# A Perceiver block on one core: layer norms that take their root on ACT and their reciprocal on DVE, in place of POOL's power

## Chip, cores and metric

The kernel runs on one core of one Trainium2 chip. The metric is the device time of one execution in microseconds (us); lower is better. PE is the matrix engine (TensorE), DVE the vector engine (VectorE), ACT the activation engine (ScalarE), POOL is GpSimd, and SP issues the DMAs (SyncE).

## The reference

64 latent vectors of 128 numbers pass through six sublayers. Two of them attend over a context of 6272 rows (one head; sixteen heads), two are self-attentions, two are mixtures of experts. A layer norm stands ahead of or behind nearly every one. Its form is always the same; one place applies it twice in a row, and the last one has four experts per half side by side and another epsilon.

```python
def _layernorm(x, axis=-1, eps=1e-05):
    m = jnp.mean(x, axis=axis, keepdims=True)
    v = jnp.var(x, axis=axis, keepdims=True)
    return (x - m) / jnp.sqrt(v + eps)
...
        x1 = _layer_norm(x + attn_out, ln1_w, ln1_b)
...
        return _layer_norm(x1 + moe_out, ln2_w, ln2_b)
```

## The kernel before, in words

There is no loop over tiles of the output: the state is one tile of 64x128, and the program is one long sequence in which every engine has its own queue, written out by hand, with semaphores between them. Steps of DVE and PE are counted in the lists `STEPS`, and `after(name)` is a wait for such a step. The order of the work is the order in which each engine's block of code issues it; nothing is scheduled by a program.

The stages by time of the profile are: context load, its transposition and the first cross-attention (0 to 40 us); the self-attention of layer 0 (40 to 52 us); the first mixture of experts with its own attention (52 to 76 us); the sixteen-head cross-attention, four pairs of blocks of 128 query rows over the whole context (80 to 249 us); the linear attention of layer 1 (249 to 262 us); the last mixture of experts (262 us to the end).

There are nine norms, numbered as in the code. Norms 0 to 7 work on a 64x128 tile: `moments` (L413, L414) leaves mean and variance in `mv[:, i]`, POOL's `inverse_root` (L819, L820) adds epsilon and raises the sum to the power -0.5 (`halfpow`), and DVE applies the result: `normed` at L418 (norm 0 to `xn1`, 1 to `xn2`, 2 to `xf`, 5 to `xn4`, 6 to `xn5`, 7 to `xt6`), L577 for norm 3 (`y3`), L608 for norm 4 (`x3`). Norm 1 has its own two lines on POOL (L844, L845), as two norms are folded into one. The last norm, called 6e here, works on 128x4 variances (L791, epsilon L794, power L887 on POOL, use L800, L801).

PE doesn't wait idle for a norm: between its last useful product and the transposition of the normed tile, the code issues a fixed number of filler products, `busy(n, bank)`, whose results nobody reads (their line in the trace is L1024, which is also the line of all products issued through the helper `one`, with tiles `ctxT_hi, ident`). The counts around the norms are `busy(8, 5)` for norm 1, `busy(1, 0)` for norm 2, `busy(2, 4)` for norm 3, `busy(18, 3)` for norms 4 and 5 together, `busy(6, 1)` and `busy(2, 1)` for norm 6, `busy(8, 7)` for norm 7 and `busy(5, 7)` for norm 6e.

Weights of the sixteen heads are folded on the side: PE multiplies them pair by pair (`fold4`) into the banks 6 and 7 in turn, and ACT copies each result out (`fold_copy`, L920), sixteen copies numbered 0 to 15 between 43 and 68 us. PE may start fold h only when copy h-2 has been made. The order of the two queues here is

```python
            fold_copy(3, 4, 5, 6, 7, 8, 9)
            act.wait_ge(*after("xfT_ps"))
```

on ACT, and on PE, after the product that ends the self-attention and feeds norm 2 (`o2_ps`, L1184):

```python
            fold4(7, 8, 9)
            ...
            busy(1, 0)
            pe.wait_ge(*after("xf"))
```

ACT computes exponentials, Copy and Identity, and Gelu in the last stage. It loads its tables three times: at the start, ahead of Gelu (L1008) and ahead of the exponential behind it (L1016).

Of the kernel before, what the change touches and what calls it, by code (L numbers as in the profile page):

```python
# [16 lines left out]
PAIRS = GROUPS // 2  # L17
# [90 lines left out]
def build(nc, t, out):  # L108
# [5 lines left out]
    with ExitStack() as ctx:  # L114
# [81 lines left out]
        halfpow = sb("halfpow", [128, 4])  # L196
# [7 lines left out]
        tiny = sb("tiny", [64, 16])  # L204
        xb1 = sb("xb1", [64, D])
# [195 lines left out]
        def _(dve):  # L401
# [19 lines left out]
            v.memset(halfpow[:], -0.5).then_inc(step("halfpow"), 1)  # L421
# [14 lines left out]
            dve.wait_ge(sig("rstd0"), 1)  # L436
# [66 lines left out]
            dve.wait_ge(sig("rstd1"), 1)  # L503
# [34 lines left out]
            dve.wait_ge(sig("rstd2"), 1)  # L538
# [37 lines left out]
            dve.wait_ge(sig("rstd3"), 1)  # L576
# [29 lines left out]
            dve.wait_ge(sig("rstd4"), 1)  # L606
# [6 lines left out]
            dve.wait_ge(sig("rstd5"), 1)  # L613
# [117 lines left out]
            dve.wait_ge(sig("rstd6"), 1)  # L731
# [32 lines left out]
            dve.wait_ge(sig("rstd7"), 1)  # L764
# [29 lines left out]
            v.tensor_scalar(ve6[:, 0, :], mv6[:, :, 1], 1e-6, None, ALU.add).then_inc(step("ve6"), 1)  # L794
# [4 lines left out]
            dve.wait_ge(sig("rstd6e"), 1)  # L799
# [7 lines left out]
        def _(pool):  # L807
# [34 lines left out]
            pool.wait_ge(*after("mv1"))  # L842

            own(g.tensor_scalar(tiny[:, 1:2], mv[:, 1, 1:2], 1.0 + 1e-5, 1e-10, ALU.mult, ALU.add))  # L844
            g.tensor_tensor(tiny[:, 7:8], tiny[:, 1:2], halfpow[0:64, 0:1], ALU.pow).then_inc(sig("rstd1"), 1)  # L845

            pool.wait_ge(*after("mv2"))
            inverse_root(tiny[:, 9:10], tiny[:, 8:9], mv[:, 2, 1:2], 1e-5, "rstd2")
# [762 lines left out]
```

## Time and profile before

| what | us |
|---|---|
| three timed runs | 281.26, 283.1, 283.66 (median 283.1) |
| the profiled execution | 282.5 |
| its span in the trace | 280.7, so 1.8 lie around the span |
| mean granted clock of PE | 0.988 of full speed |
| busy PE, DVE, ACT, POOL | 262.0, 189.9, 143.7, 139.4 |

All times of rows are counted from the start of the span. A row of the timeline gives start, duration, engine, line and tiles, and in square brackets how long the engine had been idle and what ended that. A row of the chain gives the pieces of the path that ended last, in order of time. Durations of PE's products are modelled and overlap by a few hundredths with what follows.

### The profile page before, as it was taken

The numbers are of one execution on the slowest core, as the hardware profiler recorded it, in microseconds if no ns is written. First come the engines' busy times: TensorE is split into PE (matmuls) and PEld (weight loads), VectorE is DVE, ScalarE is ACT, GpSimd is POOL, SyncE is SP. The second block draws the span as 40 slices with busy tenths as digits, with TensorE's granted clock in tenths as the row PEclk, the third lists the DMA queues.
The fourth block names the chain that finished last, engine by engine and source line by source line (L and its number), as shares of the span: only waits on it lengthen the run. The fifth ranks groups of instructions, "written<-read, shape, count | busy, mean of one in ns | idle before, by whom it ended". The sixth has DMA issues, their size and how long they took to land.

```text
span 280.7 us, 7646 instructions
## 1 busy us (share of the span) xinstructions
PE 262.0 (93%) x3292; PEld 211.4 (75%) x3292; DVE 189.9 (68%) x417; ACT 143.7 (51%) x287; POOL 139.4 (50%) x94
## 2 busy tenths in 40 slices
PE   2999979889998799999999999999999999989994
PEld 2664856555466489999999998999998999954492
DVE  4497534543438898878968888968889864453334
ACT  1693614231136566765765665766566767722030
POOL 1494940203123557666765765766775757801102
PEclk9999999999899799999999999999999999999999
DMA  5669970000000000000000000000000000000000
GB/s 169 252 198 330 411 210 4 0 0 0 2 0 0 2 2 4 0 4 2 2 2 2 2 4 0 2 2 4 2 2 2 0 2 2 4 2 0 0 4 5
DMA packets 4092, 11.48 MB, mean 41 GB/s; under 512 B 901, under 2 KB 1429, under 8 KB 3802
## 3 DMA queue, kind: packets, MB, share of 16 engines
q1 hardware_dynamic: 4058, 10.99, 11.7%
q8 instruction: 26, 0.43, 0.7%
q14 instruction: 8, 0.07, 0.1%
HBM read 10.95 MB, written 0.03 MB: 39 GB/s over the span
## 4 chain that ended last, share of the span: by engine, by line
PE 83%; DVE 7%; ACT 3%; issue 2%; POOL 1%; DMA 1%; SPq 1%; POOLq 0%; ACTq 0%; DVEq 0%
PE bank L1024 12%; PE bank L1360 8%; PE bank L1345 8%; PE bank L1347 8%; PE bank L1319 7%; PE bank L1321 7%; PE bank L1320 7%; PE bank L1277 7%; PE bank L1055 2%; PE bank L1375 1%; PE bank L1480 1%; DVE ctxT_lo L460 1%; DVE cm L471 1%; DMA rows<-in_rows 1%; PE bank L1101 1%
## 5 line engine op out<-in xcount | busy, mean ns | idle before, releaser
L873 POOL TENSOR_TENSOR prob<-prob 128x1024 f16<-128x1024 f32 (+1 forms) x50 | 102.1, 2045 | 53.4 <-ACT prob L974 53.4
L973 ACT ACTIVATE prob<-bank 128x512 f16<-128x512 f32 (+1 forms) x100 | 59.2, 592 | 55.4 <-DVE bank L655 54.5
L655 DVE TENSOR_TENSOR bank<-bank,shift 128x512 f32<-128x512 f32 x96 | 66.3, 698 | 25.2 <-PE bank L1321 24.0
L1319 PE MATMUL bank<-qk_hi,ctxT_hi 128*128 128x128 f16 x388 | 69.9, 220 | 0.8 <-ACT acc L961 0.8
L1321 PE MATMUL bank<-qk_hi,ctxT_lo 128*128 128x128 f16 x388 | 69.9, 220 | 0.0
L1320 PE MATMUL bank<-qk_lo,ctxT_hi 128*128 128x128 f16 x388 | 69.9, 219 | 0.0
L621 DVE TENSOR_REDUCE cm<-bank 128x1 f32<-128x512 f32 (+1 forms) x96 | 58.9, 648 | 4.6 <-PE bank L1277 4.4
L974 ACT ACTIVATE prob<-bank 128x512 f32<-128x512 f32 (+1 forms) x100 | 59.5, 595 | 0.0
L1345 PE MATMUL bank<-ctx_hi,prob 128*128 128x129 f16 x392 | 50.6, 222 | 1.7 <-ACT prob L974 1.7
L1347 PE MATMUL bank<-ctx_lo,prob 128*128 128x128 f16 x392 | 50.6, 221 | 0.0
L1347 PEld LDWEIGHTS bank<-ctx_lo,prob 128*128 128x128 f16 x392 | 38.7, 99 | 4.5
L1320 PEld LDWEIGHTS bank<-qk_lo,ctxT_hi 128*128 128x128 f16 x388 | 37.9, 98 | 4.8 <-issue 0.2
L1345 PEld LDWEIGHTS bank<-ctx_hi,prob 128*128 128x128 f16 x392 | 38.6, 99 | 2.3 <-issue 1.8
L1319 PEld LDWEIGHTS bank<-qk_hi,ctxT_hi 128*128 128x128 f16 x388 | 38.0, 98 | 1.6 <-ACT acc L961 1.0
L1321 PEld LDWEIGHTS bank<-qk_hi,ctxT_lo 128*128 128x128 f16 x388 | 37.9, 98 | 0.0
L1277 PE MATMUL bank<-ctxT_hi,qk_hi 128*128 128x512 f16 (+1 forms) x96 | 35.5, 372 | 0.5 <-DVE cm L621 0.4
L1360 PE MATMUL bank<-ctx_hi,prob 128*128 128x129 f16 x392 | 31.3, 220 | 0.0
L1024 PE MATMUL bank<-ctxT_hi,ident 128*128 128x512 f16 x99 | 27.2, 388 | 0.0
L819 POOL TENSOR_SCALAR tiny<-mv 64x1 f32<-64x1 f32 x7 | 1.7, 238 | 49.7 <-DVE mv L414 49.7
L1360 PEld LDWEIGHTS bank<-ctx_hi,prob 128*128 128x128 f16 x392 | 24.9, 98 | 0.5
L1024 PEld LDWEIGHTS bank<-ctxT_hi,ident 128*128 128x128 f16 x99 | 7.9, 98 | 11.7 <-issue 5.4
L1024 PE MATMUL bank<-w 64*128 64x128 f32 (+1 forms) x68 | 10.0, 308 | 6.2 <-DMA rows<-in_rows 5.3
(327 smaller groups left out, 347.3 us busy)
## 6 DMA issues: line engine op xcount, KB each, us to landing
ctx<-in_ctx SPq DMA_DIRECT2D x4, 512.0 KB, 3.7
w<-in_w SPq DMA_DIRECT2D x2, 1024.0 KB
w<-in_ctx SPq DMA_DIRECT2D x2, 512.0 KB, 6.5
w<-in_w SPq DMA_DIRECT2D x3, 256.0 KB, 10.5
const<-in_const SPq DMA_DIRECT2D x1, 643.0 KB, 4.5
wv<-in_L_attn_Wv SPq DMA_DIRECT2D x1, 512.0 KB, 6.7
ew<-in_ew SPq DMA_DIRECT2D x1, 512.0 KB
w<-in_wq4t SPq DMA_DIRECT2D x1, 512.0 KB, 7.7
```

The lines of the kernel that those rows point to most:

```text
L621: v.reduce_max(dst, bank[6 + n % 2][:, 0:width], AX).then_inc(sig("strip_max"), 1)
L655: v.tensor_tensor(o, o, over(shift4[:, g % 4, :], 4), ALU.add).then_inc(sig("shifted4"), 1)
L873: g.tensor_tensor(pl4[:, s, 0:width], P[:, s, 0:width], ph4[:, s, 0:width], ALU.subtract).then_inc(sig("prob4_lo"), 1)
L973: a.activation(ph4[:, s, at], bank[2 * s + j][:, 0:width], ACT.Exp, scale=SOFT)
L974: a.activation(P[:, s, at], bank[2 * s + j][:, 0:width], ACT.Exp, scale=SOFT).then_inc(sig("prob4"), 1)
L1024: return mm(o, lhsT, rhs, start=True, stop=True)
L1319: mm(o, ctxT_hi[:, tile, :], qk_hi[:, at], start=(i == 0), stop=False)
L1320: mm(o, ctxT_hi[:, tile, :], qk_lo[:, at], start=False, stop=False)
L1321: ins = mm(o, ctxT_lo[:, tile, :], qk_hi[:, at], start=False, stop=(i == len(tiles) - 1))
L1345: mm(o[:, 0:D + 1], ph4[:, s, a:a + 128], ctx_hi1[:, tile, 0:D + 1], start=(kind == "block" and b == 0 and g % 2 == 0 and i == 0), stop=False)
L1347: ins = mm(o[:, 0:D], ph4[:, s, a:a + 128], ctx_lo[:, tile, :], start=False, stop=False)
L1360: ins = mm(sums4(p)[:, t, 0:D + 1], pl4[:, s, a:a + 128], ctx_hi1[:, tile, 0:D + 1], start=False, stop=(kind == "rest" and i == len(todo) ...
```

## The change

Every root is moved from POOL to ACT as a Sqrt activation with epsilon as its bias, and DVE takes the reciprocal of its result just ahead of the line that uses it. Sqrt is in another table than Exp and Gelu, so `preload_act_table` is written ahead of each group of functions: before there were three table loads, now there are seventeen. POOL loses all its power and epsilon instructions, and DVE loses the epsilon addition of norm 6e (L794). POOL's sums `x3b` and `x4b` wait for `x3` and for the last part of `x4`. No line of the PE block changes.

```diff
-            def inverse_root(dst, tmp, var, eps, name):
-                own(g.tensor_scalar(tmp, var, eps, None, ALU.add))
-                g.tensor_tensor(dst, tmp, halfpow[0:64, 0:1], ALU.pow).then_inc(sig(name), 1)
...
+            def root(i, scale=1.0, e=0):
+                act.wait_ge(*after(f"mv{i}"))
+                a.activation(roots[:, i:i + 1], mv[:, i, 1:2], ACT.Sqrt, bias=eps[0:64, e:e + 1], scale=scale).then_inc(
+                    sig(f"root{i}"), 1)
+            a.preload_act_table(ACT.Sqrt)
+            act.wait_ge(*after("eps"))
+            root(0)
...
+            a.preload_act_table(ACT.Exp)
             SOFT = 1.0 / (ROOT * UP)
...
             a.activation(gate5[:, 0:1], col("stdp"), ACT.Exp, scale=-1.0).then_inc(sig("gate5"), 1)
+            a.preload_act_table(ACT.Sqrt)
...
+            root(1, 1.0 + 1e-5, 1)
+            a.preload_act_table(ACT.Exp)
             fold_copy(0)
...
-            fold_copy(3, 4, 5, 6, 7, 8, 9)
+            fold_copy(3, 4)
+            a.preload_act_table(ACT.Sqrt)
+            fold_copy(5, 6)
+            root(2)
+            fold_copy(7, 8, 9)
...
             ins.then_inc(sig("q3"), 1)
+            a.preload_act_table(ACT.Exp)
             fold_copy(11, 12)
...
-            fold_copy(13, 14, 15)
+            fold_copy(13, 14)
+            a.preload_act_table(ACT.Sqrt)
+            root(3)
+            a.preload_act_table(ACT.Exp)
+            fold_copy(15)
...
             a.activation(eg3[:], lg3[:], ACT.Exp, bias=neg3[:, 0:1], accum_out=sum3[:, 0:1]).then_inc(sig("eg3"), 1)
+            a.preload_act_table(ACT.Sqrt)
             act.wait_ge(*after("exp3_ps"))
             a.activation(exp3, bank[0][:, :].rearrange("p (e f) -> p e f", e=4), ACT.Copy).then_inc(sig("exp3"), 1)
+            root(4)
+            root(5)
+            a.preload_act_table(ACT.Exp)
...
                 exponentials(n)
+            a.preload_act_table(ACT.Sqrt)
             turned_copy(PAIRS - 1)
+            root(6)
+            a.preload_act_table(ACT.Exp)
...
+            a.preload_act_table(ACT.Sqrt)
+            root(7)
             a.preload_act_table(ACT.Gelu)
...
             a.activation(d6[:, 1:2], d6[:, 0:1], ACT.Exp).then_inc(sig("e6"), 1)
+            a.preload_act_table(ACT.Sqrt)
+            act.wait_ge(*after("mv6e"))
+            a.activation(ve6[:, 0, :], mv6[:, :, 1], ACT.Sqrt, bias=eps[:, 2:3]).then_inc(sig("root6e"), 1)
```

On DVE each of the eight norms gets the same edit, and norm 6e one of its own:

```diff
-            dve.wait_ge(sig("rstd7"), 1)
+            dve.wait_ge(sig("root7"), 1)
+            own(v.reciprocal(tiny[:, 5:6], roots[:, 7:8]))
             normed(xt6[:], x5[:], 7, tiny[:, 5:6], "xt6")
...
-            v.tensor_scalar(ve6[:, 0, :], mv6[:, :, 1], 1e-6, None, ALU.add).then_inc(step("ve6"), 1)
             for e in range(4):
                 ins = v.scalar_tensor_tensor(o6b[:, e, :], zv[:, e, :], mv6[:, e, 0:1],
...
-            dve.wait_ge(sig("rstd6e"), 1)
+            dve.wait_ge(sig("root6e"), 1)
+            own(v.reciprocal(ve6[:, 1, :], ve6[:, 0, :]))
             own(v.tensor_tensor(w4_6[:, 2, :], ve6[:, 1, :], w4_6[:, 1, :], ALU.mult))
```

How the queues stand around norm 2. First ACT before, from the exponential of the self-attention to the copy of the transposed `xf`; rows that write `big` are the fold copies 3 to 9, then 10:

```order
L933 ACTIVATE ctx32<-ctx32 128x256
L920 ACTIVATE big<-bank7 128x2x128
L920 ACTIVATE big<-bank6 128x2x128
L920 ACTIVATE big<-bank7 128x2x128
L920 ACTIVATE big<-bank6 128x2x128
L920 ACTIVATE big<-bank7 128x2x128
L920 ACTIVATE big<-bank6 128x2x128
L920 ACTIVATE big<-bank7 128x2x128
L938 ACTIVATE xfT<-bank1 128x128
```

Seven copies stand in a row with nothing between them. The same stretch of ACT now, where `roots<-mv` is the Sqrt:

```order
L930 ACTIVATE ctx32<-ctx32 128x256
L915 ACTIVATE big<-bank7 128x2x128
L915 ACTIVATE big<-bank6 128x2x128
L932 ACT_TABLE_LOAD
L915 ACTIVATE big<-bank7 128x2x128
L915 ACTIVATE big<-bank6 128x2x128
L882 ACTIVATE roots<-mv,eps 64x1
L915 ACTIVATE big<-bank7 128x2x128
L915 ACTIVATE big<-bank6 128x2x128
L915 ACTIVATE big<-bank7 128x2x128
L939 ACTIVATE xfT<-bank1 128x128
```

A table load stands ahead of copies 5 and 6, and the Sqrt with its wait for `mv2` stands ahead of copies 7, 8 and 9. DVE at norm 6e before, from the moments of the four experts on; `ve6` is variance plus epsilon, the `w4` of the third row is the product `o6b`, that of the fifth is `wf6`:

```order
L791 BN_AGGR mv6<-st6 128x2 x4
L794 TENSOR_SCALAR ve6<-mv6 128x4
L796 SCALAR_TENSOR_TENSOR w4<-bank5,mv6,lng6 128x128 x4
L800 TENSOR_TENSOR w4_6<-ve6,w4_6 128x4
L801 TENSOR_TENSOR w4<-const,w4_6 128x256
```

And DVE at the same place now:

```order
L802 BN_AGGR mv6<-st6 128x2 x4
L806 SCALAR_TENSOR_TENSOR w4<-bank5,mv6,lng6 128x128 x4
L810 RECIPROCAL ve6<-ve6 128x4
L811 TENSOR_TENSOR w4_6<-ve6,w4_6 128x4
L812 TENSOR_TENSOR w4<-const,w4_6 128x256
```

The addition ahead of the four products is gone, and a reciprocal stands behind them.

## Rows read from the trace of the kernel before

**Rows 1.** Chain that ended last, stretches around the norms: start, us, what.
```profile
52.65 0.39 ACT big L920
53.09 0.71 PE bank L1024 x4
...
68.38 0.54 PE bank L1024 x2
...
75.69 3.99 PE bank L1024 x18
...
253.18 1.91 PE bank L1440 x4
...
263.72 0.57 POOL tiny L820
```

**Rows 2.** Timeline at norm 7.
```profile
262.42 1.90 PE L1024 MATMUL bank<-ctxT_hi,ident 128*128 128x512 f16 x8
...
263.16 0.17 DVE L414 BATCH_NORM_AGGREGATE mv<-stat 64x2 f32<-64x6 f32 x1
...
264.32 0.34 DVE L418 TENSOR_SCALAR xt<-x,mv,tiny 64x128 f32<-64x128 f32 x1 [0.98 <-POOL tiny L820]
```

**Rows 3.** Groups by line and form: busy us, mean ns, idle before.
```profile
L928 ACT ACTIVATE Q<-bank,bqh,const 128x64 f32<-128x64 f32 x2 | 0.7, 401 | 0.3 <-PE bank L1024 0.3
...
L492 DVE RECIPROCAL rden<-bank 64x1 f32<-64x1 f32 x1 | 0.2, 160 | 0.8 <-PE bank L1129 0.8
```

**Rows 4.** Timeline, end of ACT's work: the last table load and the exponential.
```profile
270.26 1.28 ACT L1016 ACT_TABLE_LOAD   x1
...
271.56 0.20 ACT L1016 ACTIVATE d<-d 128x1 f32<-128x1 f32 x1
...
271.86 0.15 DVE L777 TENSOR_SCALAR d<-d 128x1 f32<-128x1 f32 x1 [0.50 <-ACT d L1016]
```

**Rows 5.** Timeline at norm 1.
```profile
40.44 1.90 PE L1024 MATMUL bank<-ctxT_hi,ident 128*128 128x512 f16 x8
...
42.17 0.34 DVE L418 TENSOR_SCALAR xn<-x,mv,tiny 64x128 f32<-64x128 f32 x1 [0.51 <-POOL tiny L845]
42.56 0.13 PEld L1153 LDWEIGHTS bank<-const,xn 64*128 64x128 f32 x1 [0.71 <-DVE xn L418]
```

**Rows 6.** Timeline at norm 2.
```profile
52.65 0.17 DVE L414 BATCH_NORM_AGGREGATE mv<-stat 64x2 f32<-64x6 f32 x1
```

**Rows 7.** Timeline: DVE's results of norms 3, 5 and 6.
```profile
68.52 0.34 DVE L577 SCALAR_TENSOR_TENSOR y<-za,tiny,wide 64x128 f32<-64x128 f32 x1 [0.83 <-POOL tiny L820]
...
79.13 0.47 DVE L418 TENSOR_SCALAR xn<-x,mv,tiny 64x128 f32<-64x128 f32 x1 [0.99 <-POOL tiny L820]
...
253.07 0.47 DVE L418 TENSOR_SCALAR xn<-x,mv,tiny 64x128 f32<-64x128 f32 x1 [0.46 <-POOL tiny L820]
```

**Rows 8.** Timeline at norm 6e.
```profile
275.14 1.12 DVE L796 SCALAR_TENSOR_TENSOR w<-bank,mv,lng 128x128 f32<-128x128 f32 x4
...
275.71 1.25 PE L1024 MATMUL bank<-ctxT_hi,ident 128*128 128x512 f16 x5
...
276.38 0.16 DVE L800 TENSOR_TENSOR w<-ve,w 128x4 f32<-128x4 f32 x1
```

**Rows 9.** Timeline of ACT: the room ahead of three instructions, in square brackets.
```profile
43.37 0.38 ACT L920 ACTIVATE big<-bank 128x256 f32<-128x256 f32 x1 [5.68 <-PE bank L1024]
...
60.59 0.66 ACT L920 ACTIVATE big<-bank 128x256 f32<-128x256 f32 x2 [1.94 <-PE bank L1024]
...
73.60 0.60 ACT L952 ACTIVATE prob<-bank 128x512 f32<-128x512 f32 x1 [1.90 <-PE bank L1245]
```

**Rows 10.** One window: us, busy by engine, then PE's granted clock, DMA share, GB/s.
```profile
71.00:72.00 1.00, 1.00 (x2) 0.34 (x2) 0.86 (x7) 0.39 (x2) 0.00 (x0) 0.50 0.00 0
```

**Rows 11.** Timeline of PE: the same kind of product at two clocks.
```profile
58.79 1.12 PE L1208 MATMUL bank<-prob,Q 128*128 128x512 f32 x2 [0.24 <-DVE prob L552]
...
70.52 2.05 PE L1244 MATMUL bank<-ew,y3T 128*128 128x512 f32 x2
```

More of the change, by code:

```diff
@@ L195, in build @@
         up16 = sb("up16", [128, 128], f16)
-        halfpow = sb("halfpow", [128, 4])
+        eps = sb("eps", [128, 3])
         block = ctx.enter_context(nc.Block())
@@ L204, in build @@
         tiny = sb("tiny", [64, 16])
+        roots = sb("roots", [64, 8])
         xb1 = sb("xb1", [64, D])
@@ L418, in normed @@
                 v.tensor_scalar(dst, src, mv[:, s, 0:1], scale, ALU.subtract, ALU.mult).then_inc(step(name), 1)
-            v.memset(halfpow[:], -0.5).then_inc(step("halfpow"), 1)
+            v.memset(eps[:, 0:1], 1e-5)
+            v.memset(eps[:, 1:2], 1e-10)
+            v.memset(eps[:, 2:3], 1e-6).then_inc(step("eps"), 1)
             v.memset(ones[:], 1.0).then_inc(step("ones"), 1)
@@ L435, in _ @@
             v.tensor_copy(bvrep[:], col("L0_xattn_bv").broadcast_to([128, 64])).then_inc(step("bvrep"), 1)
-            dve.wait_ge(sig("rstd0"), 1)
+            dve.wait_ge(sig("root0"), 1)
+            own(v.reciprocal(tiny[:, 0:1], roots[:, 0:1]))
             normed(xn[:], x0[:], 0, tiny[:, 0:1], "xn1")
@@ L502, in _ @@
             own(v.tensor_copy(V3[:, :, 8], k("pair3")))
-            dve.wait_ge(sig("rstd1"), 1)
+            dve.wait_ge(sig("root1"), 1)
+            own(v.reciprocal(tiny[:, 7:8], roots[:, 1:2]))
             normed(xn[:], x1[:], 1, tiny[:, 7:8], "xn2")
@@ L537, in _ @@
             dve.wait_ge(sig("w3_loaded"), 80)
-            dve.wait_ge(sig("rstd2"), 1)
+            dve.wait_ge(sig("root2"), 1)
+            own(v.reciprocal(tiny[:, 9:10], roots[:, 2:3]))
             normed(xf[:], x2[:], 2, tiny[:, 9:10], "xf")
@@ L575, in _ @@
                                        ALU.subtract, ALU.mult))
-            dve.wait_ge(sig("rstd3"), 1)
+            dve.wait_ge(sig("root3"), 1)
+            own(v.reciprocal(tiny[:, 11:12], roots[:, 3:4]))
             v.scalar_tensor_tensor(y3[:], za3[:], tiny[:, 11:12], spread("L0_ffn_ln1_b"),
@@ L605, in _ @@
                                        ALU.subtract, ALU.mult))
-            dve.wait_ge(sig("rstd4"), 1)
+            dve.wait_ge(sig("root4"), 1)
+            own(v.reciprocal(tiny[:, 13:14], roots[:, 4:5]))
             dve.wait_ge(sig("x2b"), 1)
@@ L612, in _ @@
             moments(x3[:], 5, "mv5")
-            dve.wait_ge(sig("rstd5"), 1)
+            dve.wait_ge(sig("root5"), 1)
+            own(v.reciprocal(tiny[:, 15:16], roots[:, 5:6]))
             normed(xn[:], x3[:], 5, tiny[:, 15:16], "xn4")
@@ L730, in _ @@
             v.tensor_scalar(wo5[:], w5[:, 3, :], gate5[:, 2:3], None, ALU.mult).then_inc(step("wo5"), 1)
-            dve.wait_ge(sig("rstd6"), 1)
+            dve.wait_ge(sig("root6"), 1)
+            own(v.reciprocal(tiny[:, 3:4], roots[:, 6:7]))
             normed(xn[:], x4[:], 6, tiny[:, 3:4], "xn5")
@@ L840, in _ @@
                         sig("acc1"), 1)
[L842 to L848, printed above, removed]
             pool.wait_ge(sig("w3_loaded"), 80)
@@ L852, in _ @@
             g.tensor_tensor(x2b[:], x2[:], spread("L0_ffn_ln2_b"), ALU.add).then_inc(sig("x2b"), 1)
[L853 to L854 removed]
             pool.wait_ge(sig("fold4_ps"), H4)
             g.memset(hz6[:], 0.0).then_inc(sig("hz6_zero"), 1)
[L857 to L861 removed]
+            pool.wait_ge(*after("x3"))
             g.tensor_tensor(x3b[:], x3[:], spread("L1_xattn_proj_b"), ALU.add).then_inc(sig("x3b"), 1)
@@ L874, in _ @@
                     sig("prob4_lo"), 1)
-            pool.wait_ge(*after("mv6"))
-            inverse_root(tiny[:, 3:4], tiny[:, 2:3], mv[:, 6, 1:2], 1e-5, "rstd6")
+            pool.wait_ge(sig("x4_part"), PAIRS)
             g.tensor_tensor(x4b[:], x4[:], spread("L1_attn_bo"), ALU.add).then_inc(sig("x4b"), 1)
-            pool.wait_ge(*after("mv7"))
-            inverse_root(tiny[:, 5:6], tiny[:, 4:5], mv[:, 7, 1:2], 1e-5, "rstd7")
             pool.wait_ge(sig("w6_loaded"), 16 * 9)
@@ L885, in _ @@
                             ALU.mult).then_inc(sig("wb6"), 1)
-            pool.wait_ge(*after("ve6"))
-            g.tensor_tensor(ve6[:, 1, :], ve6[:, 0, :], halfpow[:, 0:4], ALU.pow).then_inc(sig("rstd6e"), 1)
         @block.scalar
```

9 lines of the change are left out of this document (removed), and 4 rows, old and new, of the table STEPS.

## The prediction

> **What bounds the kernel now.** I read the chain that ended last first, at the norms [rows 1]. The reader is to see which engine stands on it there. It is POOL at norm 7 (263.72), but PE's own queue ahead of norm 3 (two fillers at 68.38), ahead of norms 4 and 5 (eighteen fillers, 3.99 us from 75.69) and at norm 6 (the bias products from 253.18), and at norm 2 it is an ACT copy (52.65) and then PE (53.09). So a shorter root can only be worth something where DVE's result comes later than the end of PE's queue. Second I read the timeline at each norm, for the distance between those two ends [rows 2, 5 to 8]. Third came the timeline of ACT, for the room that the table loads have [rows 4, 9], and last PE's granted clock by windows [rows 10, 11].
>
> **The path that is replaced.** At norm 7 the moments end at 263.16 + 0.17 = 263.33 and the normalisation starts at 264.32, which is 0.99 us for POOL's two instructions and the hand-overs on both sides [rows 2]. The new path is a hand-over to ACT, a Sqrt, a hand-over to DVE, a reciprocal and DVE's wait for itself. The reciprocal of a 64x1 tile takes 0.16 [rows 3]. No Sqrt runs in this kernel. From below it is bounded by the exponential of one column with constant scale, 0.20 [rows 4], and from above by the 64-column Identity whose bias and scale both come from tiles, 0.40 [rows 3]; I take the middle, 0.30, since one operand comes from a tile here. ACT to DVE took 0.10 in the last stage, from 271.56 + 0.20 to 271.86 [rows 4]; I take the same for DVE to ACT and 0.04 for DVE's wait for itself, which is a guess. That makes 0.10 + 0.30 + 0.10 + 0.16 + 0.04 = 0.70, so the norm's result comes 0.29 us earlier. With the Sqrt's two ends and 0.1 either way for the hand-overs it is 0.1 to 0.5.
>
> **Norm by norm, on the path.**
> Norm 7: the eight fillers end at 262.42 + 1.90 = 264.32, and `xt6` is ready at 264.32 + 0.34 = 264.66 [rows 2]. With 0.29 less it is ready at 264.37, still behind the fillers. All 0.29 count, and at most 0.34 could. Term: -0.29.
> Norm 1: the fillers end at 42.34 and PE starts the transposition at 42.56 [rows 5]. Only these 0.22 can be gained, and 0.29 is more. Term: -0.22, from 0 to -0.22.
> Norm 3: `y3` is ready at 68.52 + 0.34 = 68.86 [rows 7], the two fillers end at 68.38 + 0.54 = 68.92 [rows 1]. PE is last already. Term: 0, at most -0.1, as ends of products are modelled.
> Norms 4 and 5: both together save 0.58 on DVE, but `xn4` is ready at 79.13 + 0.47 = 79.60 [rows 7] and the eighteen fillers, a number that isn't changed, end at 75.69 + 3.99 = 79.68 [rows 1]. Term: 0, at most -0.1.
> Norm 6: `xn5` is ready at 253.54 [rows 7] while PE works on its bias products until 255.09 and two fillers behind them [rows 1]. Term: 0.
> Norm 0: DVE waits for the first weights there, long after the root; the added reciprocal of 0.16 stands ahead of work that waits for PE. Term: 0, at most +0.2.
> Norm 6e: the four products end at 275.14 + 1.12 = 276.26, and the use of the root starts at 276.38, right behind POOL's power [rows 8]. Now POOL is out of it, but the reciprocal stands in DVE's queue behind the four products. 276.26 + 0.16 + 0.04 is 276.46, 0.08 later than before; the removed epsilon addition ahead of the products gives about as much back. The fillers there end at 275.71 + 1.25 = 276.96, so an earlier result has little to win. Term: 0, from -0.1 to +0.1.
>
> **Norm 2 is where the change costs.** PE has fold 9 behind copy 7 (a fold waits for the copy two before it). In the chain copy 7 starts at 52.65 and PE's fold at 53.09, and from there PE runs on without a gap [rows 1]. The normed tile isn't what it waits for. Now `root(2)` stands ahead of copy 7, and it waits for the moments, which end at 52.65 + 0.17 = 52.82 [rows 6]. So ACT, the engine of the waiting instruction, holds copies 7, 8 and 9 behind it, and PE waits for copy 7. The copy comes 52.82 - 52.65 = 0.17 later for the wait and 0.30 for the Sqrt: 0.47. The hand-over adds up to 0.1, and two activations in a row overlap by about as much, so I keep 0.45. Everything behind it on PE moves by that. Term: +0.45, from +0.2 (a short Sqrt, some slack that I don't see) to +0.7. Nothing less than zero is possible here, because PE's queue is the later one.
>
> **Table loads.** Fourteen are added, each 1.28 us of ACT. All that a load precedes was waited for by ACT before; the room in square brackets is 5.68 ahead of copy 0 (shared now with the Sqrt of norm 1, which leaves 43.37 - 41.5 = 1.9 us), 1.94 ahead of copies 11 and 12, and 1.90 ahead of the experts' copy at 73.60 [rows 9]. These are the three smallest ones on which PE depends soon; 1.28 fits into each with at least 0.6 to spare. The load ahead of copies 5 and 6 moves these by half a us, and PE needs them only after the sixteen products of the self-attention's output. The load behind the last Gelu was there before. Term: 0. If that cover were gone each load would show in full. The instruction behind a load starts 0.02 after its end, 270.26 + 1.28 = 271.54 against 271.56 [rows 4].
> The Trainium skill (ScalarE: Activation LUTs, What ACT_TABLE_LOAD costs) says that a switch costs the load of about 1283 ns and a drain of about 1380 ns besides, some 2.66 us; that speaks against this change. The trace agrees with the load and shows no drain behind or ahead of it at 270.26. By the page's figure the three places would be late by 0.7 to 0.8 us each.
>
> **POOL and DVE.** POOL loses sixteen small instructions and two of its sums move forward; nothing on the path waits for it afterwards. DVE gains eight reciprocals that are counted above.
>
> **Sum.** -0.29 - 0.22 + 0.45 = -0.06 us, so about 282.4 against the 282.5 of the profiled execution. The median of the runs shown is 283.1, 0.6 above it, by which the result would be 283.0. I put the forecast between the two: 282.7.
>
> **The clock is larger than all of these.** In 71 to 72 us PE was granted 0.50 of its speed [rows 10], the 1.2 GHz level, after a stretch in which it was busy with small products; a pair of products that takes 1.12 at full clock took 2.05 [rows 11]. The mean of the span is 0.988, so 0.012 x 280.7 = 3.4 us of full clock were lost; the page's line of the clock shows two slices below nine tenths that stand out, so about 1.7 us each. The runs shown differ by 2.4 us, which would fit one such stretch more or less.
>
> **Rivals.**
> (a) Slower: one stretch of half clock more. Place: norm 2. PE waits there for copy 7 already, and the change adds 0.45 us to the wait. From the point where this tips the chip's grant down, the products behind run at half speed. For it: the clock fell in this part of the program already, and most small waits are here. Against: PE's wait stays below a microsecond, and the clock held through longer ones. Price 1.7: 284.4.
> (b) Faster: the stretch at 71 us goes away, as the products ahead of it shift by half a us against the chip's grant. For it: the spread of the runs. Against: nothing in the change makes PE busier there. 281.0.
> (c) A switch of tables holds ACT for twice the row, 2.57 us. Then copies 11 and 12 come 2.57 - 1.94 = 0.63 late, the copy at 73.60 0.67, and behind norm 1 the copy 0 and the query copies about 0.4 for PE: +1.7, so 284.4. Against it stands the 0.02 behind the load [rows 4]. This is the skill's rule for the drain as a mechanism of this kernel.
> (d) The gains come in full, that is, PE's fillers don't bound and each of eight norms gives 0.29: 2.3 less, 280.4. Against: norms 3, 5 and 6 in rows 1 and 7.
>
> **Chances.** Forecast 0.57; (a) 0.12, (b) 0.12, (c) 0.08, (d) 0.04; something else 0.07, on either side. The forecast's own range is 282.0 to 283.5: the terms' bounds together are -0.7 to +0.8. The range for 8 in 10 goes to the other cases on both sides: 280.9 to 284.5. A measurement of this kernel tells about 1% from no change, which is 280.3 and 285.9. None of the cases reaches these by itself, only two together or the unnamed ones: faster 0.07, within 1% 0.85, slower 0.08.
>
> **What would show it.** The time from the moments to the normalisation at norm 7 should fall from 0.99 to about 0.7, and PE's transposition of `xt6` come 0.3 behind DVE's moments earlier. At norm 2 ACT should show the Sqrt ahead of copy 7, and PE's wait for that copy grow by 0.45. At norms 3, 5 and 6 PE's transpositions should stand right behind their fillers, with DVE's result waiting. No activation behind a load should start late. I am wrong if PE waits for ACT where it didn't before (beyond norm 2), if a Sqrt takes over 0.4, or if the number of half-clock stretches differs; in the last case the arithmetic above may hold and the time still miss.

## The result, and the profile after

| | runs | us, median | lowest to highest | ratio to before, with its interval |
|---|---|---|---|---|
| before | 4 | 282.87 | 281.26 to 283.66 | |
| changed | 4 | 291.12 | 290.45 to 292.62 | 1.0307 (1.0242 to 1.0371) |
| changed, again | 12 | 285.72 | 281.21 to 293.87 | 0.9994 (0.9939 to 1.005) |
| changed, a third time | 12 | 284.81 | 281.62 to 297.02 | 0.9999 (0.9944 to 1.0054) |

The first comparison says 3% slower; two later ones, with three times the runs, say no difference. (A ratio leaves out runs over 1.5% above the fastest of the same kernel beside it, which left out none of the first four runs of the changed kernel, all at a low clock of 0.941 to 0.958; the medians here, and all counts by clock below, use every run.) Three things have to be explained: the 8 us of the first comparison, the spread, and what the change does beneath it.

The page of the changed kernel's first profiled execution (290.45 us, span 288.7), head and clock line:

```profile
span 288.7 us, 7662 instructions
...
PEclk9999999755589979999999999999999999999999
```

Three slices in a row stand at five tenths. The kernel before had only short dips, of which [rows 10] shows one. Windows of the same execution (columns as in [rows 10]):

```profile
53.00:54.00 1.00, 1.00 (x5) 0.59 (x4) 0.93 (x3) 0.38 (x1) 0.72 (x2) 0.99 0.00 0
54.00:55.00 1.00, 1.00 (x3) 0.15 (x1) 0.19 (x1) 0.00 (x0) 0.00 (x0) 0.50 0.00 0
...
80.00:81.00 1.00, 1.00 (x3) 0.48 (x2) 0.86 (x5) 0.98 (x2) 0.00 (x0) 0.50 0.00 0
81.00:82.00 1.00, 1.00 (x3) 0.09 (x2) 0.84 (x3) 0.33 (x1) 0.00 (x0) 0.86 0.00 0
```

From 54.0 to 81.3 us PE is granted half its clock, the 1.2 GHz level. With one more short stretch, 3.4 us at 101.8, that is 30.7 us; before it was 6.8 (3.4 at 69.3, 3.4 at 93.2). Where the extra time lies can be read from DVE's results: from `x2` (input of norm 2) to the end of the mixture of experts and the transposed `xn4` it takes 37.43 us (50.95 to 88.38), before 27.95 (52.01 to 79.96). That is 9.48 more. The stretch from `xn4` through the sixteen heads to `x4` is the same (171.33, 171.28). The start gives 1.15 us back (38.71 to DVE's reciprocal `rden`, against 39.86), in a stage of loads and transpositions that moves by as much between executions of one and the same kernel (38.71, 40.01 and 39.92 in the three profiles of the changed one).

What stands ahead of the fall is what the prediction had looked at. Timeline of the changed kernel at norm 2, ACT and PE:

```profile
51.59 0.17 DVE L415 BATCH_NORM_AGGREGATE mv<-stat 64x2 f32<-64x6 f32 x1
51.79 0.29 ACT L882 ACTIVATE roots<-mv,eps 64x1 f32<-64x1 f32 x1 [2.36 <-DVE mv L415]
51.99 0.63 ACT L915 ACTIVATE big<-bank 128x256 f32<-128x256 f32 x2
...
52.41 0.71 PE L1042 MATMUL bank<-w 64*128 64x128 f32 x4 [0.84 <-ACT big L915]
53.05 0.48 PE L1209 MATMUL bank<-rows,ones 1*128 1x128 f32 x2
```

PE's fold 9 has waited 0.84 us for copy 7, which stands behind the Sqrt. The kernel before has 0.46 there, in PE's timeline:

```profile
53.09 0.71 PE L1024 MATMUL bank<-w 64*128 64x128 f32 x4 [0.46 <-ACT big L920]
```

In the changed kernel the clock falls 1.6 us behind the start of that fold (52.41, 54.0). So the first theory was **W**: this longer wait tips the clock (rival (a) of the prediction, at a higher price). Its rival: the length of half-clock stretches varies by itself from run to run, in both kernels, and the first comparison drew four good runs of one and four bad ones of the other.

### The profile page after: what moved, and what is told of

It reads as the page before. It is cut to its first block, busy times and chain, and to the rows that moved or that the text cites. A ratio compares the mean times of both kernels' runs of the same rounds, so it can differ in the third digit from the quotient of the medians.

```text
span 288.7 us, 7662 instructions
## 1 busy us (share of the span) xinstructions
PE 270.7 (94%) x3292; PEld 215.7 (75%) x3292; DVE 191.9 (66%) x427; ACT 162.8 (56%) x309; POOL 131.9 (46%) x77
## 4 chain that ended last, share of the span: by engine, by line
PE 85%; ACT 7%; DVE 4%; issue 2%; DMA 1%; SPq 1%; POOLq 0%; DVEq 0%; ACTq 0%
PE bank L1042 16%; PE bank L1378 8%; PE bank L1363 8%; PE bank L1365 7%; PE bank L1337 7%; PE bank L1339 7%; PE bank L1338 7%; PE bank L1295 7%; ACT ctxT_hi L896 2%; ACT ctx_hi L891 2%; PE bank L1393 1%; PE bank L1498 1%; DMA rows<-in_rows 1%; PE bank L1119 1%; ACT ctx L1001 1%
## 5 line engine op out<-in xcount | busy, mean ns | idle before, releaser
L1337 PE MATMUL bank<-qk_hi,ctxT_hi 128*128 128x128 f16 x388 | 69.9, 219 | 0.8 <-ACT acc L971 0.8
L1339 PE MATMUL bank<-qk_hi,ctxT_lo 128*128 128x128 f16 x388 | 69.9, 220 | 0.0
L1338 PE MATMUL bank<-qk_lo,ctxT_hi 128*128 128x128 f16 x388 | 69.9, 219 | 0.0
L1042 PE MATMUL bank<-ctxT_hi,ident 128*128 128x512 f16 x99 | 30.0, 418 | 0.0
L1042 PE MATMUL bank<-w 64*128 64x128 f32 (+1 forms) x68 | 12.6, 364 | 6.7 <-DMA rows<-in_rows 5.4
L1042 PEld LDWEIGHTS bank<-w 64*128 64x128 f32 (+1 forms) x68 | 9.5, 244 | 10.1 <-DMA rows<-in_rows 5.4
```

Source lines behind the costliest of these rows:

```text
L1042: return mm(o, lhsT, rhs, start=True, stop=True)
L1337: mm(o, ctxT_hi[:, tile, :], qk_hi[:, at], start=(i == 0), stop=False)
L1338: mm(o, ctxT_hi[:, tile, :], qk_lo[:, at], start=False, stop=False)
L1339: ins = mm(o, ctxT_lo[:, tile, :], qk_hi[:, at], start=False, stop=(i == len(tiles) - 1))
```

## The same change without the clock

The third profile of the changed kernel has the same span (280.7) and mean clock (0.988) as that of before, and its stretches in the same places (69.9 and 93.8), so the two can be laid side by side. Each number is the distance between the starts of two DVE instructions:

| stretch | before | changed | difference | forecast |
|---|---|---|---|---|
| `rden` to moments of norm 1 | 1.05 | 1.47 | +0.42 | none |
| moments of norm 1 to its use | 1.26 | 0.93 | -0.33 | -0.22 for PE |
| `x2` to the transposed `xf` behind norm 2 | 4.96 | 5.34 | +0.38 | +0.45 |
| `z` to the transposed `y3`, norm 3 | 2.72 | 2.65 | -0.07 | 0 |
| `zb` to the transposed `xn4`, norms 4, 5 | 3.69 | 3.66 | -0.03 | 0 |
| `x4` to the transposed `xn5`, norm 6 | 4.63 | 4.63 | 0 | 0 |
| `x5` to the copy of the router's logits, norm 7 | 7.53 | 7.09 | -0.44 | -0.29 |
| last statistics to the last sum, norm 6e | 4.46 | 4.39 | -0.07 | 0 |

With +0.14 of small differences in the stretches between, the sum is zero: the spans are equal. The forecast was -0.06. Two of the places, in the timeline of the changed kernel's third profile. Norm 7, DVE and ACT:

```profile
262.92 1.90 PE L1042 MATMUL bank<-ctxT_hi,ident 128*128 128x512 f16 x8
...
263.66 0.17 DVE L415 BATCH_NORM_AGGREGATE mv<-stat 64x2 f32<-64x6 f32 x1
263.87 0.29 ACT L882 ACTIVATE roots<-mv,eps 64x1 f32<-64x1 f32 x1 [4.36 <-DVE mv L415]
264.18 1.28 ACT L1023 ACT_TABLE_LOAD   x1
264.20 0.15 DVE L775 RECIPROCAL tiny<-roots 64x1 f32<-64x1 f32 x1 [0.36 <-ACT roots L882]
264.39 0.34 DVE L419 TENSOR_SCALAR xt<-x,mv,tiny 64x128 f32<-64x128 f32 x1
264.78 0.13 PEld L1489 LDWEIGHTS bank<-const,xt 64*128 64x128 f32 x1 [0.46 <-DVE xt L419]
```

From the end of the moments (263.83) to the use it takes 0.56, against 0.99 in [rows 2]. The parts are the Sqrt 0.29, the reciprocal 0.15 and three hand-overs of 0.04; the prediction had 0.30, 0.16 and 0.24 for these. PE now starts at 264.78, where its fillers end by the model (264.82). And norm 1, DVE and the weight load of PE:

```profile
39.92 0.16 DVE L496 RECIPROCAL rden<-bank 64x1 f32<-64x1 f32 x1 [0.80 <-PE bank L1147]
...
40.69 0.34 DVE L498 SCALAR_TENSOR_TENSOR x<-bank,rden,xb 64x128 f32<-64x128 f32 x1 [0.61 <-PE bank L1042]
...
42.13 0.15 DVE L508 RECIPROCAL tiny<-roots 64x1 f32<-64x1 f32 x1
42.32 0.34 DVE L419 TENSOR_SCALAR xn<-x,mv,tiny 64x128 f32<-64x128 f32 x1
42.71 0.14 PEld L1171 LDWEIGHTS bank<-const,xn 64*128 64x128 f32 x1 [0.80 <-DVE xn L419]
```

The root's path behind the moments is shorter here too, but DVE's `x` starts 0.61 us behind the reciprocal. The chain of the same profile shows that nothing recorded holds it: PE's last product for it ended 0.5 earlier.

```profile
39.89 0.29 PE bank L1042 x2
40.22 0.47 issue
40.69 0.35 DVE x L498
```

Before, with the same two instructions, that idle time is 0.19. So norm 1 loses 0.42 ahead of the moments and gains 0.33 behind them. This is taken up in the third group of experiments.

## Experiments

In the expectations W is the theory of the wait, and W' the same narrowed, by which a longer wait only makes long stretches likelier; the other letters are rivals by which the fall of the clock doesn't hang on it. All kernels of this part compute the whole reference. Runs differ by their clock more than by anything else, so beside the median stand two figures. "Good" is the number of runs with a mean granted clock of 0.976 or more, "bad" that below 0.96. The **intercept** compares kernels at equal clock: over all runs of all kernels the time fits an intercept of each kernel plus 0.80 x (1 - mean clock) x span, with a remainder of 0.64 us; each +- is one standard error. It is 280.02 (+-0.08, 127 runs) for the kernel before and 279.81 (+-0.14, 28 runs) for the changed one, 0.21 +-0.16 less. The four runs of the first comparison by themselves have 279.4 +-0.3: with the clock taken out nothing is left of the 8 us.

**First group: is it the wait at norm 2?** e1 puts the Sqrt behind copy 8, so that PE's wait is as before:

```diff
-            root(2)
-            fold_copy(7, 8, 9)
+            fold_copy(7, 8)
+            root(2)
+            fold_copy(9)
```

> The changed kernel with one edit: ACT takes copies 7 and 8 first and the Sqrt of norm 2 behind them, so PE waits for copy 7 as long as in the kernel before (about 0.46 us). Theory W (PE's wait of 0.84 us ahead of fold 9 tips the clock to half, and the products behind it hold it there until 81 us): the stretch at half clock from 54 us is gone, at most the 3.4 us stretch near 70 is left, and the time is 282 to 283, about 8.5 less than the changed kernel. Rival T (not this wait but the sum of the other edits, the table loads or the shifted phase of the program, brings the clock down): 290 to 292 as before the edit.

e2 takes the kernel before and adds the wait alone, with one activation of a 64x1 tile behind it:

```diff
-            fold_copy(3, 4, 5, 6, 7, 8, 9)
+            fold_copy(3, 4, 5, 6)
+            act.wait_ge(*after("mv2"))
+            a.activation(spare[:, 0:1], mv[:, 2, 1:2], ACT.Identity, bias=mv[:, 2, 0:1], scale=1.0).then_inc(
+                sig("spare"), 1)
+            fold_copy(7, 8, 9)
```

> The kernel before, POOL's roots and its three table loads kept, with one Identity activation on a 64x1 tile that waits for the moments of norm 2 and stands ahead of copy 7; nobody uses its result. It gives PE the longer wait and nothing else of the change. Theory W: PE's wait grows from 0.46 to about 0.85, the clock falls behind it and the time is 288 to 292. Rival T: only the 0.4 us of the wait, 283.3.

e3 keeps the change and fills PE's wait with two fillers:

```diff
-            fold4(7, 8, 9)
+            fold4(7, 8)
+            busy(2, 0)
+            fold4(9)
```

> The changed kernel with two more filler products (0.43 us) on PE between fold 8 and fold 9, inside the wait for copy 7; the order on ACT is as in the changed kernel. Theory W: PE's idle time there falls from 0.84 to about 0.4, the clock stays up and the time is about 282.5, although the wait for copy 7 is as long. Rival T: 291. A second rival, that the delay of copy 7 itself costs the time and not the clock: 291.

e4 keeps the change but leaves norm 2 on POOL, with the queues of ACT as before there and two table loads fewer.

> The changed kernel with norm 2 alone back on POOL's power and without its Sqrt load and the Exp load behind it (15 loads are left). Theory W: no longer wait, 282 to 283. Rival T (the other seven norms and their loads do it): 290 or more. Between them would mean that both take part.

| | runs | median | lowest to highest | good, bad | intercept | ratio |
|---|---|---|---|---|---|---|
| e1 | 10 | 282.87 | 279.65 to 292.68 | 7, 1 | 279.0 +-0.21 | 0.9953 (0.9885 to 1.0021) |
| e2 | 4 | 290.43 | 283.27 to 299.91 | 1, 2 | 280.09 +-0.33 | |
| e3 | 10 | 283.57 | 281.09 to 290.77 | 6, 1 | 279.90 +-0.21 | 0.9918 (0.9848 to 0.9988) |
| e4 | 4 | 286.35 | 280.02 to 293.35 | 2, 2 | 278.75 +-0.33 | |

The medians of e1, e2 and e3 follow W at first sight: low without the longer wait or with fillers in it, high with it. That of e4 (286.35, no longer wait) doesn't, and neither do the single runs. The kernel before itself ran between 282.4 and 299.7 us beside this group (21 runs, median 287.25) and between 280.9 and 300.0 over all 127 runs beside this group and the later ones, and e4 ran at 293.35 once. In the slowest profile, that of e2 (299.9 us, clock 0.92), the fall isn't behind copy 7 at all. PE's timeline and the windows of e2:

```profile
49.92 1.98 PE L1189 MATMUL bank<-acc,const 64*64 64x128 f32 x9 [0.68 <-DVE acc L530]
```

```profile
48.00:50.00 2.00, 1.32 (x18) 1.09 (x18) 1.30 (x4) 1.04 (x3) 0.00 (x0) 1.00 0.06 12
50.00:52.00 2.00, 2.00 (x11) 2.00 (x12) 0.47 (x1) 0.00 (x0) 0.00 (x0) 0.54 0.00 0
```

The clock falls at 50.2, behind the 0.68 us that PE waits for DVE's `acc`, a wait of both kernels, and ahead of the moments of norm 2 and of everything that e2 had added. W as first put falls: such a stretch comes without the longer wait. What e2's longer wait does can't be seen in its profile, as PE at half clock comes so late that it waits for copy 7 no longer than in the kernel before:

```profile
55.02 1.22 PE L1029 MATMUL bank<-w 64*128 64x128 f32 x4 [0.46 <-ACT big L921]
```

**Second group: the odds.** c1 and c2 are the changed kernel, run twelve times each.

> The changed kernel itself, unedited, run in turn with the kernel before. In the four runs so far its clock was 0.941 to 0.958 and its time 290 to 293; the kernel before ranged over 282 to 300 in the runs that stood beside the first experiments, with a clock of 0.92 to 0.988, and runs of equal clock took equal time. Theory W' (the change makes stretches at half clock more likely, by the longer wait at norm 2): median 288 to 292, and at least 2 us above the kernel before in the same job. Rival L (the clock varies by itself from run to run in both kernels, and the first comparison drew four good runs for the one and four bad ones for the other): the medians agree within 1.5 us and both kernels show runs at 282 and at 290.

> The changed kernel once more, for the count of runs by clock. So far 6 of its 16 runs had a clock of 0.976 or more, and of the kernel before 31 of 54 (four of them known by their time alone). Theory L: the share of the changed kernel comes near to one half, and at equal clock its runs are 0 to 0.6 us below those of the kernel before (282.7 at 0.988, 284.6 at 0.982). Theory W': its share stays at a third or less while the kernel before in this job has a half.

Times against mean clock, medians at the commonest values, of the kernel before (the 127 runs beside all experiments) and of the changed one (28 runs, the first four with them):

| mean clock | before: us (runs) | changed: us (runs) |
|---|---|---|
| 0.994 | 281.59 (8) | 281.21 (1) |
| 0.988 | 282.77 (30) | 282.5 (5) |
| 0.982 | 284.44 (23) | 284.16 (6) |
| 0.97 | 287.05 (18) | 286.8 (3) |
| below 0.96 | 26 runs, up to 299.96 | 11 runs, up to 297.02 |
| share at 0.976 or more | 68 of 127 | 13 of 28 |

At equal clock the changed kernel is 0.25 to 0.38 us below the kernel before in this table (0.21 +-0.16 by the intercepts), and both run anywhere between 281 and 297 or 300. The shares of good runs, 54% and 46%, can't be told apart with these numbers (such a difference or a larger one comes by chance about one time in two). The shares of bad runs, 26 of 127 and 11 of 28, differ more (one time in 20 by chance), but four of the eleven are the first comparison itself; without them it is 7 of 24 bad and 13 of 24 good, which is no difference that can be told. So the first comparison's 8 us lie in the clock that its runs were granted. That all four were bad is a rare draw by the later share (0.29 to the fourth power, less than one time in 100), and nothing on record says whether something else in that session took part.

Whether the 0.38 us moves the odds a little stays open as well. Of the changed kernel's three profiles two have a stretch that starts behind its wait for copy 7 (27.3 us from 54.0, 10.2 us from 54.6), but the third, e7 and e16 have the same wait of 0.84 and no stretch there, and the profile of e14 (third group) has one, 10.2 us from 53.2, behind the short wait:

```profile
52.32 0.71 PE L1045 MATMUL bank<-w 64*128 64x128 f32 x4 [0.46 <-ACT big L917]
```

All runs with the wait of 0.84 and no filler in it, the first four left out (24 of the changed kernel, 12 each of e7 and e16), are 26 good and 13 bad of 48, near the 54% and 20% of the kernel before. That is still too few for a shift of less than about a fifth.

e5 is e1 with three more fillers behind folds 5 and 6 and two ahead of fold 9; e6 is the kernel before with the same five; e7 is the changed kernel with the first three alone.

> The changed kernel with the Sqrt of norm 2 behind copies 7 and 8, and with PE's two idle waits around there filled: three fillers ahead of the self-attention's output product (idle 0.7 us before), two between fold 8 and fold 9 (idle 0.46 us). If PE's idle waits at 48 to 53 us decide the clock (W'), nearly all runs are at clock 0.98 or more and the median is 281 to 283. If the clock varies by itself (L), the runs spread from 282 to 294 as those of the kernel before.

> The kernel before, with the same five fillers in the same two waits and nothing of the change. W': median 282 to 283.5 with few runs over 286, below the kernel before in this job. L: same spread as the kernel before. The difference to e5_order_and_fillers is then what the norms on ACT are worth when the clock is out of it: 0.5 us less for e5 by the terms of the prediction (0.29 at norm 7, 0.22 at norm 1).

> The changed kernel with three fillers in the first wait alone (ahead of the self-attention's output product); the order on ACT and the 0.84 us wait ahead of fold 9 stay as the change has them. If the sum of the idle time in this stretch counts, this does as much as e3_fillers_in_gap: median 283 to 285. If the wait at norm 2 alone decides: 289 to 292. L: the spread of the kernel before.

e11 goes the other way: the kernel before with eight activations instead of e2's one, so that PE waits much longer for copy 7 (1.64 us in its profile, where the clock was at half already).

> The kernel before with eight small Identity activations on ACT ahead of copy 7, behind a wait for the moments of norm 2, results unused. PE then waits about 2.3 us for copy 7 (0.46 before, 0.84 with the change). A dose for the clock: if a longer idle wait of PE at this place brings the clock down (W'), nearly all runs have a clock under 0.97 and the median is 290 or more. L: the same mixture of clocks as the kernel before, shifted by 1.9 us: 284.6 at 0.988, median about 287.

| | runs | median | lowest to highest | good, bad | intercept | ratio |
|---|---|---|---|---|---|---|
| e5 | 7 | 280.7 | 279.76 to 292.36 | 4, 1 | 279.17 +-0.25 | 0.9879 (0.9806 to 0.9953) |
| e6 | 12 | 286.09 | 281.61 to 293.49 | 6, 2 | 280.28 +-0.19 | 0.9992 (0.9936 to 1.0049) |
| e7 | 12 | 285.84 | 281.39 to 293.07 | 5, 5 | 279.94 +-0.20 | 0.999 (0.9938 to 1.0042) |
| e11 | 6 | 289.27 | 284.89 to 294.04 | 1, 3 | 281.20 +-0.27 | 1.0114 (1.0012 to 1.0215) |

e11 costs 1.2 us at equal clock, less than the 1.9 expected, and one run in six is good. That fits W' but is too few runs to show it; in its profile the clock fell at 50.5, again behind the wait for `acc` and ahead of the long wait, so the profile doesn't speak for W'. The fillers of e6 and e7, in one or two of PE's waits, do nothing that can be seen.

**Third group: the single terms.** Norms 4 and 5 together save 0.8 us on DVE (`zb` to `xn4`: 2.86 before, 2.01 changed), hidden behind eighteen fillers. e9 is e1 with `busy(15, 3)` for `busy(18, 3)`; e10 is the same edit on the kernel before.

> e1 (Sqrt of norm 2 behind copies 7 and 8) with 15 in place of 18 fillers under norms 4 and 5. The prediction said that PE's eighteen fillers, not DVE, end last there. Then three fewer (0.22 us each) let PE's transposition come 0.5 to 0.65 us earlier, as the root on ACT has made DVE's result that much earlier: at equal clock 0.6 below e1, that is 281.2 at 0.988. Rival: DVE was last after all and nothing moves, 281.9 at 0.988.

> The kernel before with 15 in place of 18 fillers under norms 4 and 5. With POOL's power DVE's result is ready just 0.08 us before the last filler, so no more than 0.1 us can come of it: 282.6 at 0.988. If this gains 0.5 as well, DVE's end was read wrongly.

The trace does as expected: `zb` to the transposed `xn4` is 3.02 in e9 (3.66 in the changed kernel) and 3.69 in e10 (3.69), where POOL's root is last either way. In e9 DVE is last by its timeline:

```profile
79.96 0.34 DVE L419 TENSOR_SCALAR xn<-x,mv,tiny 64x128 f32<-64x128 f32 x1
80.64 0.13 PEld L1276 LDWEIGHTS bank<-const,xn 64*128 64x128 f32 x1 [0.42 <-DVE xn L419]
```

The time doesn't show the 0.64 us: e9 has 279.22 +-0.27 against e1's 279.0 +-0.21, with 6 runs (median 287.35) and one good one. e10 is at 280.08 +-0.19 (12 runs, median 283.65, ratio 0.9982, 0.9934 to 1.0031), as before.

The stall of 0.42 us at norm 1 was in every profile whose DVE queue has the change's instructions and no other (1.46 or 1.47 from `rden` to the moments in the three of the changed kernel, e1, e3, e5, e7, e9), and in none of before, e2, e6, e10, e11, e17 (1.05 or 1.06). But e4 has 1.06 too, and its DVE differs by one memset at the start and one reciprocal less in front of norm 2, long behind the place. DVE's timeline of e4:

```profile
39.27 0.16 DVE L498 RECIPROCAL rden<-bank 64x1 f32<-64x1 f32 x1 [0.80 <-PE bank L1146]
39.64 0.34 DVE L500 SCALAR_TENSOR_TENSOR x<-bank,rden,xb 64x128 f32<-64x128 f32 x1 [0.21 <-PE bank L1041]
```

So the memset was put alone, on the changed kernel (e16) and on e1 (e12). e14 is e12 with fifteen fillers.

```diff
+            v.memset(pad[:], 0.0)
```

> The changed kernel with one more memset of an unused 128x4 tile at the start of DVE's queue. If the late start of x1 (0.47 us after PE's product, 0.42 more than before) hangs on the place in DVE's queue, it is gone: from the reciprocal of the first softmax to the moments of norm 1 1.05 us in place of 1.46, and 0.4 us less at equal clock, 282.1 at 0.988. If it comes from the wait for ACT or from the Sqrt, it stays at 1.46. The clock: about half of the runs at 0.976 or more.

> e1 (Sqrt of norm 2 behind copies 7 and 8) with the same memset. 0.4 us below e1 and 1.3 below the kernel before at equal clock: 281.3 at 0.988. If the place in the queue isn't the cause: as e1, 281.9.

> e12 with 15 fillers in place of 18 under norms 4 and 5. The trace of e9 showed from zb3 to xnT4 3.02 us in place of 3.66 in e1, yet its six runs were no faster at equal clock. If the 0.6 us count: 280.7 at 0.988, 1.9 below the kernel before. If something behind gives them back: as e12.

| | runs | median | good, bad | intercept | ratio |
|---|---|---|---|---|---|
| e16 | 12 | 282.6 | 8, 1 | 279.32 +-0.19 | 0.9946 (0.99 to 0.9993) |
| e12 | 13 | 283.15 | 7, 3 | 279.42 +-0.19 | 0.9948 (0.9901 to 0.9995) |
| e14 | 6 | 287.44 | 1, 2 | 278.99 +-0.28 | 1.0131 (1.0061 to 1.02) |

In all three `rden` to the moments is 1.05 or 1.06 again. One memset more at the start of DVE's queue takes away 0.42 us of stall 39 us later; e16 is 0.49 +-0.24 below the changed kernel at equal clock. That this edit removes the stall is shown. Why isn't: the memset moves the place of everything behind it in DVE's queue, but its tile also moves the addresses of the tiles allocated behind it, and no run has the one without the other. The edit costs something as well, in the last stage: from the last statistics to the last sum it is 4.50 or 4.51 in the five profiles with the memset and 4.38 or 4.39 in the changed kernel and e1, so 0.3 us net. e12 should have been 0.4 below e16 and 0.3 below e1, and isn't (+0.10 +-0.27, +0.42 +-0.28): the trace has the stall gone, the time doesn't show it there, and this stays unexplained. e14, three fillers fewer than e12, is 0.43 +-0.34 below it, which is what e9 should have shown against e1.

**Fourth group: three of PE's waits at once.** In the passage where the clock falls PE waits for `acc` (49 us), for copy 7 (52.5) and, two stages on, for copy 11 (60.5). A fourth wait, 0.24 us for DVE's `prob` at 58, is left as it is. e15 is e12 with seven fillers in all three; e18 is e15 again; e17 is the kernel before with the same seven.

```diff
+            busy(3, 0)
...
-            fold4(7, 8, 9)
+            fold4(7, 8)
+            busy(2, 0)
+            fold4(9)
...
-            fold4(11, 12, 13)
+            fold4(11, 12)
+            busy(2, 0)
+            fold4(13)
```

> e12 with seven fillers in three idle waits of PE (three at 49 us, two at 52.5 us, two at 60.5 us). If PE's idle waits set the odds of half clock, more than two thirds of the runs have a clock of 0.976 or more; e5, with the first five, had 4 of 7. If not, about a half.

> e15 unedited, once more. If the fillers in three idle waits of PE keep the clock up: again two thirds or more of the runs at 0.976 or more, median 282 to 283, and at least 1.5 us below the kernel before. If the first draw was luck: about a half, median near 284.

> The kernel before with the same seven fillers in the same three waits, POOL's roots kept. If fillers there keep the clock up, whatever engine takes the roots: two thirds or more at 0.976 or more and a median of 283 to 284. If about a half: the fillers alone don't do it, and e15's ten of twelve were luck or need the shorter norms.

| | runs | median | lowest to highest | good, bad | intercept | ratio |
|---|---|---|---|---|---|---|
| e15 | 12 | 282.12 | 279.18 to 287.47 | 10, 0 | 279.3 +-0.19 | 0.994 (0.9894 to 0.9985) |
| e18 | 12 | 282.11 | 279.94 to 288.73 | 11, 0 | 279.42 +-0.19 | 0.9965 (0.9925 to 1.0005) |
| e17 | 12 | 283.49 | 280.08 to 287.49 | 11, 0 | 279.79 +-0.19 | 1.0008 (0.9962 to 1.0054) |

PE's timeline in e17 at the first two waits, where e2 has the gap of 0.68 (the fillers are the rows with `ctxT_hi,ident`):

```profile
48.33 0.82 PE L1024 MATMUL bank<-ctxT_hi,ident 128*128 128x512 f16 x3
49.09 1.96 PE L1185 MATMUL bank<-acc,const 64*64 64x128 f32 x16
50.97 0.72 PE L1024 MATMUL bank<-w 64*128 64x128 f32 x8
51.63 0.60 PE L1024 MATMUL bank<-ctxT_hi,ident 128*128 128x512 f16 x2
52.16 0.71 PE L1024 MATMUL bank<-w 64*128 64x128 f32 x4
```

These two waits are gone, and the clock line of its page has one dip:

```profile
PEclk9999999999999799999999999999999999999999
```

With seven fillers 32 of 36 runs are good and none is bad, against 68 and 26 of 127 of the kernel before. The share of the kernel before varies between sessions (good from 7 of 21 to 19 of 30), so the fair comparison is with its runs in the same two sessions: 32 good and 7 bad of 53 (by chance about 1 time in 250, and 1 in 25). That holds with the roots on ACT and with them on POOL. So fillers in all three waits do make stretches of half clock rarer, and the change isn't needed for it. Which wait matters isn't separated: e5 and e6, with five of the seven, have 10 good of 19, no more than the kernel before, and no run fills the wait at 60.5 alone. Nor does a run put the seven elsewhere, so that it works through the idle time, and not through the products added, is argued and not shown. Other places stay: the profiles of e2, e6 and e9 have a stretch of 10.2 to 13.6 us behind 256 us.

The ratios hardly show the fillers, for the reason given at the first table. The mean over all runs does: 282.6, 282.2 and 283.1 us against 285.9 and 286.0 for the kernel before in the two sessions. e15 and its repeat are the steadiest version of the study: 282.1 us median both times, where the kernel before has 284.6 to 284.8 beside it (the 280.7 of e5 rests on seven runs, one of them at 292.4). At equal clock they are 0.4 +-0.2 below e17, which is what the roots on ACT are worth there with the order of copies mended and the stall gone.

## Why the prediction was right or wrong, point by point

- **Path of the root.** The length 0.70 is 0.56. The Sqrt (0.30 forecast, 0.29 measured) and the reciprocal (0.16, 0.15) were right, the hand-overs were too long: 0.04 each where 0.10, 0.10 and 0.04 stood.
- **Norm 7**, -0.29: right in mechanism, mis-sized by that, -0.44. The cap of 0.34 was too low as well; it left out PE's own 0.04 for the hand-over, and the ends of products are modelled to a few hundredths.
- **Norm 2**, +0.45: right, +0.38 (PE's wait 0.46 to 0.84), and undone by e1, where `x2` to the transposed `xf` is 4.96 again. e1 gains more at equal clock than this, 0.8 +-0.25; the rest is unexplained.
- **Norms 3 to 6 and 6e**, nothing: right, -0.07, -0.03, 0, -0.07, and rival (d), all gains in full, falls with it. Norm 0 can't be read, as the start moves by over 1 us between executions. e9 shows the cover of norms 4 and 5 for what it was: three fillers fewer give 0.64 in the trace.
- **Norm 1**, -0.22: wrong, +0.09. The part behind the moments came (-0.33; with the moments that much later the end of PE's fillers, 42.41, no longer bounds PE's start at 42.71), but a stall of 0.42 stands ahead of them, which no row of before shows and no step of the prediction allowed for.
- **Table loads**, nothing: right. There are sixteen in the trace, thirteen more than before (not seventeen, and not fourteen more), each 1.28 us. Where something waits behind one it starts 0.02 after: the copy ahead of norm 2 (47.48 + 1.28 = 48.76, copy at 48.78, rows below), and the last exponential (270.33 + 1.28 = 271.61, at 271.63 in the third profile). Rival (c) falls with it. The Trainium skill (ScalarE: Activation LUTs, What ACT_TABLE_LOAD costs) adds a drain of about 1380 ns to a switch; the rows here show none, neither ahead of a load nor behind it.

ACT's timeline of the changed kernel's first profile, the load ahead of copies 5 and 6:

```profile
47.08 0.39 ACT L915 ACTIVATE big<-bank 128x256 f32<-128x256 f32 x1 [0.89 <-PE bank L1042]
47.48 1.28 ACT L932 ACT_TABLE_LOAD   x1
48.78 0.66 ACT L915 ACTIVATE big<-bank 128x256 f32<-128x256 f32 x2
```

- **Small slips of counting**: POOL loses 17 instructions (94 to 77) and not sixteen, DVE gains nine reciprocals and not eight, and the upper bounds of the terms add up to +0.9 and not +0.8. None of them matters to the result.
- **The clock** is the step that failed. The prediction named it "larger than all of these", and then took the 2.4 us between three runs of before for its spread: "one such stretch more or less". 127 runs of the kernel before spread over 19 us, and single stretches last up to 27.3 us. So the range, 280.9 to 284.5, was far too narrow for either kernel: it holds 54 of those 127 runs, 10 of the 24 later runs of the changed kernel, and none of its first four. Rival (b), a stretch fewer, comes by itself too: the mean clock was 0.994 in 8 of 127 runs of the kernel before and in 1 of 28 of the changed one. Rival (a) had the place and its own price, 1.7, for a short stretch; the stretch that starts there cost 9.2 us against the third profile of the same kernel. That the change makes it likelier isn't shown. The sum of the other terms, -0.06, met the 0 of the two profiles at equal clock, partly by luck: a gain at norm 7 that was 0.15 larger than forecast stands against a loss at norm 1 where 0.22 of gain was forecast.

## What to carry to other kernels

Ahead of believing a few per cent in either direction, look at the mean granted clock of each run of both kernels, and compare times at equal clock or over a dozen runs each; four against four were 3% apart here, and twelve against two dozen, twice, not at all. Where a kernel has a passage of small products with waits of half a microsecond on PE, fillers in all of these waits can be worth more than what an edit saves in the same passage (about 3 us in the mean here, against some tenths). And moving a small operation to another engine is worth what the engine that ends last there waits for it: here one norm of nine paid, and an instruction queued ahead of copies that PE waits for took that back.

## What the runs showed of the hardware

- **The clock's long stretches.** The profiles show stretches of half clock from 3.4 to 27.3 us, nearly all of them between 50 and 112 us, three of them behind 256 us. The same kernel has 3.4 us in one execution and 10.2 or 27.3 in another (the changed one: 27.3 and 3.4; 10.2; 3.4 and 3.4). Per microsecond of half clock the runs lose 0.40 us (half of the 0.80 of the fit). The Trainium skill (TensorE: Matmul & The Clock Gate, Terms) puts the penalty at the throttled time x (1 - K/N), 0.5 us here; the runs lie below it. PE is 83% of the chain that ended last in the kernel before, and 0.83 x 0.5 is 0.42, an estimate that fits.
- **A stall without a recorded cause.** 0.42 us on DVE at 40 us, in eight profiles, gone with one memset and its tile more at the start of the program.
- **Small operations.** Sqrt of 64x1 with a bias from a tile 0.29, of 128x4 0.30; reciprocal of 64x1 0.15; hand-over between ACT and DVE 0.04 in either direction at norm 7, but 0.10 from the last exponential to DVE in [rows 4]; a table load 1.28, and 0.02 until what follows starts.
